# Moving the router's per-token loop into the joint attention pass of a fused graph layer

**Profiler page.** One profiled execution on the slowest core, in us unless ns is written; L12 is line 12 of the kernel. 1 busy time (PEld: TensorE's weight loads), 2 busy tenths in 40 slices (PEclk: granted clock), 3 DMA queues, 4 the chain that ended last, 5 costly groups with the idle time before them and its releaser, 6 DMA issues. The chain is left out here.

```text
span 3975.5 us, 62909 instructions
## 1 busy us (share of the span) xinstructions
PE 3282.7 (83%) x21812; PEld 2607.8 (66%) x21813; DVE 1939.0 (49%) x4487; ACT 1128.3 (28%) x2419; POOL 1533.0 (39%) x1514
## 2 busy tenths in 40 slices
PE   7966889889888879999899985888888888669950
PEld 7964666666666558899799984454555554459950
DVE  4843555555555645444422224555554544543347
ACT  2332333333333323333312212222222221313321
POOL 1334565665655500000000006655655553223347
PEclk9987999999999979999899996999989988569975
DMA  5646676777777555444566637676766663646777
GB/s 198 220 166 198 215 230 211 222 224 217 221 216 219 168 162 152 133 134 139 151 123 87 87 66 255 214 223 220 223 217 206 220 211 98 214 158 237 243 234 271
DMA packets 276411, 755.64 MB, mean 190 GB/s; under 512 B 86636, under 2 KB 99647, under 8 KB 272903
## 3 DMA queue, kind: packets, MB, share of 16 engines
q0 software_dynamic: 97216, 385.59, 32.2%
q1 hardware_dynamic: 178886, 366.15, 31.3%
HBM read 676.48 MB, written 167.42 MB: 212 GB/s over the span
## 5 line engine op out<-in xcount | busy, mean ns | idle before, releaser
L938 POOL DMA_INDIRECT k_rows<-tab,k_pick x576 | 584.7, 1015 | 421.7 <-PE k_num L1393 214.0
L2192 POOL DMA_INDIRECT m_rows<-tab,a_e x460 | 479.5, 1042 | 377.1 <-PE m_out L2537 207.0
L1393 PE MATMUL k_num<-k_rows,k_wt 128*32 128x385 f32 (+1 forms) x3200 | 341.1, 496 | 66.7 <-issue 49.0
L143 PE MATMUL g_prod<-g_w_hi,g_h_h 128*128 128x384 f32 x768 | 258.6, 337 | 11.2 <-DVE g_h_l L1803 11.2
L1393 PEld LDWEIGHTS k_num<-k_rows,k_wt 128*32 128x32 f32 x3200 | 108.3, 110 | 230.5 <-issue 198.0
L145 PE MATMUL g_prod<-g_w_hi,g_h_l 128*128 128x384 f32 x768 | 258.0, 336 | 0.0
L144 PE MATMUL g_prod<-g_w_lo,g_h_h 128*128 128x384 f32 x768 | 258.0, 336 | 0.0
L1655 PE MATMUL f_prod<-f_a_h,f_w_hi 128*128 128x512 f32 (+1 forms) x672 | 254.3, 378 | 2.0 <-DVE f_w_lo L1598 2.0
L1657 PE MATMUL f_prod<-f_a_h,f_w_lo 128*128 128x512 f32 (+1 forms) x672 | 246.9, 367 | 0.0
L1656 PE MATMUL f_prod<-f_a_l,f_w_hi 128*128 128x512 f32 (+1 forms) x672 | 246.7, 367 | 0.0
L2517 PE MATMUL m_pj<-a_w,m_at 128*128 128x384 f32 x600 | 233.5, 544 | 14.2 <-DVE m_x L2302 10.7
(11 more groups left out here) (372 smaller groups left out, 7611.8 us busy)
## 6 DMA issues: line engine op xcount, KB each, us to landing
agg<-k_outb SPq DMA_DIRECT2D x100, 384.0 KB
f_a_in<-agg SPq DMA_DIRECT2D x100, 384.0 KB, 7.4
g_h<-h SPq DMA_DIRECT2D x25, 1024.0 KB, 12.1
ys<-e_y SPq DMA_DIRECT2D x56, 384.0 KB
h<-f_e SPq DMA_DIRECT2D x16, 1024.0 KB, 5.1
tab<-q_xn SPq DMA_DIRECT2D x25, 388.5 KB, 5.5
tab<-g_row SPq DMA_DIRECT2D x25, 385.5 KB, 4.3
m_own<-tab SPq DMA_DIRECT2D x25, 385.5 KB
```

The source lines that it names most:

```text
L143: pe.matmul(out, x_hi[k], w_hi[k], start=(k == 0), stop=False)
L938: pool.indirect_dma_start(rows[:, place(u, n), :], None, dram["tab1"], at, bounds_check=bound, oob_is_err=False).then_inc(rows_in[i], 16)
L1393: mm = pe.matmul(num[i][o, 0:n], wt[u % 2][:, v, o], rows[:, place(u, 2 * (half + v) + g), a:a + n], start=(v == 0), stop=(v == 1), tile_p ...
L2192: pool.indirect_dma_start(rows[:, place(h, c) + k, :], None, tab, at, bounds_check=bound, oob_is_err=False).then_inc(rows_in[h % 2], 16)
```

**Old kernel.**

| | before |
|---|---|
| time, median of 3 | 3534.2 us |
| span of the profiled execution, its own time | 3975.5 us |
| TensorE matmul busy | 3282.7 us, 83% |
| VectorE busy | 1939.0 us, 49% |
| ScalarE busy | 1128.3 us, 28% |
| GpSimd busy | 1533.0 us, 39% |
| DMA, mean over the span | 190 GB/s |

**Computes.**

```python
xn = layernorm(x)
x = x + gnn(xn, edge_index) + performer_attention(xn)     # "joint pass": second gnn layer + attention
# experts
xn = layernorm(x)                                         # no gain, no bias
logits = xn @ Wr + br                                     # 768 x 8
gate, idx = top2(softmax(logits)), renormalised
out = sum over the 2 experts of gate * (gelu(xn @ W1[e] + b1[e]) @ W2[e] + b2[e])
x = x + layernorm(out) * ln_g + ln_b                      # ln_b is added to x ahead of time: "shifted residual"
```

**Patch.** The loop over tokens leaves `phase_route`. Its steps run inside the joint pass, one to three tiles behind it: VectorE takes the moments, norms the tile and adds `ln_b`; GpSimd takes the reciprocal root; TensorE transposes into the two banks of the row sums and multiplies by the router's weights in the projection's bank; the joint loop has two more turns at its end. The joint pass stores the normed tile and the shifted residual instead of `x2`, and the logits stay in SBUF. The ring has 32 blocks instead of 36. The loads and splits of the second expert weights now stand beside the chain on all tokens, through six staging buffers, ten splits of sixteen on GpSimd; the list products have twelve spot buffers instead of four. The experts' pass no longer handles the residual, and ten residual tiles instead of six are loaded ahead of the combination. The old loop remains as a branch for inputs with long edge lists, which this input does not take.

```diff
-REST = 6
+REST = 10
...
-    RING = 36
+    RING = 32
...
                 def store(t):
                     if merged:
-                        sp.wait_ge(out_done, t + 1)
+                        sp.wait_ge(xn_done, t + 1)
+                        sp.dma_start(dram["xn2"][t * P:(t + 1) * P, :], xn[:, :]).then_inc(xn_out, 16)
+                        sp.wait_ge(xs_done, t + 1)
                     else:
                         sp.wait_ge(res_done, 2 * t + 2)
-                    sp.dma_start(dram["x2" if merged else "res"][t * P:(t + 1) * P, :], x[t % XR][:, :]).then_inc(stored[t % XR], 16)
+                    sp.dma_start(dram["xs" if merged else "res"][t * P:(t + 1) * P, :], x[t % XR][:, :]).then_inc(stored[t % XR], 16)
...
+                    if merged and t >= 2:
+                        layernorm_rstd(pool, mv, vps, rstd, keep["ln_eps"], keep["minus_half"], mean_done, vps_done, rstd_done, t - 2)
+                if merged:
+                    for t in (NT - 2, NT - 1):
+                        layernorm_rstd(pool, mv, vps, rstd, keep["ln_eps"], keep["minus_half"], mean_done, vps_done, rstd_done, t)
...
+                def norm_turned(u):
+                    act.wait_ge(xn_turned, 2 * u + 1)
+                    if u:
+                        act.wait_ge(part_full, u)
+                    act.activation(xt[:, 0:3, :].rearrange("p k n -> p (k n)"), out_b[0][:, 0:384], ACT.Copy).then_inc(xta_done, 1)
+
+                def parts_out(u):
+                    act.wait_ge(part_full, u + 1)
+                    if u:
+                        act.wait_ge(log_full, u)
+                    act.activation(lt[:, :], pj[:, 0:P], ACT.Copy).then_inc(lt_done, 1)
...
+                        if merged and t >= 3 and g == 0:
+                            parts_out(t - 3)
+                        if merged and 2 <= t < NT + 2 and g == 5:
+                            norm_turned(t - 2)
...
+                def moments(u):
+                    for i in range(2):
+                        dve.bn_stats(st[:, i, :], x[u % XR][:, i * (D // 2):(i + 1) * (D // 2)]).then_inc(st_done, 1)
+                    dve.wait_ge(st_done, 2 * u + 2)
+                    if u:
+                        dve.wait_ge(xn_done, u)
+                    dve.bn_aggr(mv[:, :], st[:, :, :]).then_inc(mean_done, 1)
+
+                def normed(u):
+                    dve.wait_ge(rstd_done, u + 1)
+                    if u:
+                        dve.wait_ge(xn_out, 16 * u)
+                        dve.wait_ge(xn_turned, 2 * u)
+                    dve.tensor_scalar(xn[:, :], x[u % XR][:, :], mv[:, 0:1], rstd[:, 0:1], ALU.subtract, ALU.mult).then_inc(xn_done, 1)
+
+                def shifted(u):
+                    if u == 0:
+                        dve.wait_ge(shift_in, 16)
+                    dve.wait_ge(xn_done, u + 1)
+                    dve.tensor_tensor(x[u % XR][:, :], x[u % XR][:, :], shift[:, :], ALU.add).then_inc(xs_done, 1)
+
+                def norm_turned(u):
+                    dve.wait_ge(xn_turned, 2 * u + 2)
+                    if u:
+                        dve.wait_ge(part_full, u)
+                    dve.tensor_copy(xt[:, 3:6, :].rearrange("p k n -> p (k n)"), out_b[1][:, 0:384]).then_inc(xtd_done, 1)
+
+                def logits_out(u):
+                    dve.wait_ge(log_full, u + 1)
+                    dve.tensor_copy(keep["logits"][:, u, :], pj[:, 0:NEXP]).then_inc(log_done, 1)
...
+                        if merged and 2 <= t < NT + 2 and g == 3:
+                            normed(t - 2)
+                        if merged and t >= 3 and g == 1:
+                            logits_out(t - 3)
...
+                        if merged and 2 <= t < NT + 2 and g == 4:
+                            shifted(t - 2)
+                        if merged and 2 <= t < NT + 2 and g == 5:
+                            norm_turned(t - 2)
...
+                        dve.wait_ge(out_done, t)
+                        moments(t - 1)
...
+                        if h >= 2:
+                            pe.wait_ge(xta_done, h - 1)
+                            pe.wait_ge(xtd_done, h - 1)
...
+                def norm_turns(u):
+                    pe.wait_ge(xn_done, u + 1)
+                    pe.wait_ge(acc_done, 2 * min(u + 2, NT))
+                    for i in range(2):
+                        for j in range(3):
+                            k = 3 * i + j
+                            mm = pe.transpose(out_b[i][:, j * P:(j + 1) * P], xn[:, k * P:(k + 1) * P], keep["ident"][:, :])
+                        mm.then_inc(xn_turned, 1)
+
+                def route_parts(u):
+                    if u == 0:
+                        pe.wait_ge(wr_in, 32)
+                    else:
+                        pe.wait_ge(log_done, u)
+                    pe.wait_ge(xta_done, u + 1)
+                    pe.wait_ge(xtd_done, u + 1)
+                    pe.wait_ge(res_done, 2 * min(u + 2, NT))
+                    for k in range(KC):
+                        q = k % 4
+                        mm = pe.matmul(pj[32 * q:32 * q + 32, 0:P], wr[:, k, :], xt[:, k, :], start=(k < 4),
+                                       stop=(k + 4 >= KC), tile_position=(0, 32 * q), skip_group_check=True)
+                    mm.then_inc(part_full, 1)
+
+                def route_logits(u):
+                    pe.wait_ge(lt_done, u + 1)
+                    pe.matmul(pj[:, 0:NEXP], lt[:, :], quarters[:, :], start=True, stop=True).then_inc(log_full, 1)
...
+                        if merged and t >= 3 and g == 0:
+                            route_parts(t - 3)
+                        if merged and t >= 3 and g == 1:
+                            route_logits(t - 3)
+                        if merged and 2 <= t < NT + 2 and g == 5:
+                            norm_turns(t - 2)
...
-    XR, S, PAD, LP, WT = 3, 3, 16, 4, 64
+    S, PAD, LP, WT, NS, LOWS = 6, 16, 4, 64, 12, 10
...
+            with sp.If(general(sp)):
...
+            for dst_, src_ in ((br, "br"), (ramp, "expert_ramp"), (iota, "row_ids")):
+                sp.dma_start(dst_[:, :], io[src_].partition_broadcast(P)).then_inc(c_in, 16)
+            for dst_, src_ in ((ids, "token_ids"), (tri, "below"), (ones, "all_ones"), (folds, "folds")):
+                sp.dma_start(dst_[:, :], io[src_]).then_inc(c_in, 16)
+            sp.dma_start(moe["b1"][:, :], io["eb1"].partition_broadcast(P)).then_inc(c_in, 16)
+            for n in range(S):
+                load_down(n)
             for k in range(KC):
                 sp.dma_start(moe["w1"][:, k, :], io["eW1"][k * P:(k + 1) * P, :]).then_inc(w_in, 16)
+            for n in range(S, len(JOBS)):
+                load_down(n)
...
+            for n in range(LOWS):
+                e, c = JOBS[n]
+                pool.wait_ge(hi_done, n + 1)
+                o = w2_h[:, c, e * D:(e + 1) * D]
+                pool.tensor_tensor(w2_l[:, c, e * D:(e + 1) * D], stage[n % S][:, :], o.bitcast(F32), ALU.subtract).then_inc(lo_done, 1)
...
+            def down_high(n):
+                e, c = JOBS[n]
+                act.wait_ge(staged[n % S], 32 * (n // S + 1))
+                act.activation(w2_h[:, c, e * D:(e + 1) * D], stage[n % S][:, :], ACT.Copy).then_inc(hi_done, 1)
+
+            for n in range(S):
+                down_high(n)
             act.wait_ge(gap_done, 1)
             act.activation(second[:, :], second[:, :], ACT.Exp).then_inc(exp_done, 1)
+            for n in range(S, len(JOBS)):
+                down_high(n)
...
-            dve.wait_ge(log_full, NT)
...
-            then(dve.tensor_tensor(lg[:, :, :], logit_b[:, 0:NT * NEXP].rearrange("p (t e) -> p t e", e=NEXP), every(br[:, :]), ALU.add))
+            then(dve.tensor_tensor(lg[:, :, :], keep["logits"][:, :, :], every(br[:, :]), ALU.add))
...
+                if n % 8 == 7 and LOWS + n // 8 < len(JOBS):
+                    down_low(LOWS + n // 8)
...
-                t, odd = j // 2, j % 2
-                if t < NT and not odd:
-                    load_xs(t)
-                if 1 <= t <= NT and odd:
-                    store_xs(t - 1)
...
-                t = j // 2 - 2
-                if j % 2 and 0 <= t < NT:
-                    if t == 0:
-                        pool.wait_ge(shift_in, 16)
-                    pool.wait_ge(xs_in[t % SR], 16 * (t // SR + 1))
-                    pool.tensor_tensor(xs[t % SR][:, :], xs[t % SR][:, :], shift[:, :], ALU.add).then_inc(xs_done, 1)
```

More of the change, by code:

```diff
@@ L1435, in setup @@
     keep["blk_in"] = s.stack.enter_context(nc.semaphore("blk_in"))
+    keep["logits"] = s.sb("logits", [P, NT, NEXP])
     keep["minus_half"] = s.sb("minus_half", [P, 1])
@@ L2251, in _ @@
                     exps(0, g)
-                for t in range(NT + 1):
+                for t in range(NT + 3 if merged else NT + 1):
                     for g in range(6):
@@ L2446, in _ @@
                             edge_maxima(t)
-                        if merged and t >= 1 and g == 4:
```

(140 more changed lines are left out.)

104 lines of the change are left out of this document (40 added, 64 removed).

**Estimate beforehand.** It took the router's block as latency-bound and the joint pass as not slack, with TensorE's added work mostly adding. Sum: 3534 - 73 (router) + 60 (joint pass) + 3 (drain) - 4 (residual tiles) = 3520 us, range 3470 to 3580 us.

**After the run.** New time over old: 1.0085, so slower.

| | before | after |
|---|---|---|
| time, median of 4 | 3533.9 us | 3562.8 us |
| ratio to before, 95% interval | | 1.0085 (1.0071 to 1.0100) |

The kernel became slower by 0.85%, about 29 us. It lies inside the range of 3470 to 3580 us, but on the other side of no change than was forecast.

What follows compares the result with a forecast made beforehand.

Steps and rivals of the forecast that it cites:

- the cost of the joint pass: Joint pass, not slack: the router's work moved there adds 2.4 us a tile over 25 tiles, 60 us.
- TensorE's added products: Joint pass: six transposes at 1.4 us a tile and seven small products at 1.0 us, mostly adding in TensorE's fixed order.
- the ring: Joint pass, rival: four more gathers waiting, 4.2 us a tile in full, 105 us, kernel 3565 us; slower overall had chance 0.38.
- VectorE's added work: Joint pass: statistics of 1.0 us a tile, plus norm and copies, counted at none because half of VectorE's time is idle.
- The saving behind the joint pass: Router's block, between joint pass and experts: 94 us removed less 21 us for weight loads, 73 us saved before the drain.
- The router's loop of 94 us: Router's block, first load to first operation on all logits: 94.2 us, latency-bound, removed; the 42.3 us chain behind it stays.
- 21 us for the weights: Beside the chain: loading the second expert weights, 4.8 MB at 230 GB/s, no longer hidden in the router's loop, counted in full.
- the drain: End of the joint pass: a longer drain, estimated to add 3 us.
- The residual tiles kept ahead: Ahead of the combination: four more residual tiles loaded early, estimated to gain 4 us.

**Why the prediction was wrong.**

**Main cause.** The change made room in SBUF by cutting the ring of gathered blocks from 36 to 32. Done alone, in the kernel before, this cut took 61 us more (ratio 1.0177, 1.0153 to 1.0202), and its profile has the joint pass 51.4 us longer; given back in the changed kernel without the router's products, with the tile normed in place, it took 1.7% away again (from 1.0074 to 0.9901). What the change saved behind the joint pass, 64.8 us, was more than paid back by the joint pass, which is 94.5 us longer, and over half of that is the ring.

**The step that failed is the cost of the joint pass.** The prediction priced it as TensorE's added products, 2.4 us a tile or 60 us, which were mostly to add; it left the ring out of the sum and counted VectorE's added work at nothing. Measured were 94.5 us, or 32.50 - 28.57 = 3.9 us a tile (rows of the kernel before are here from a second profile of it, of an execution of 3534.8 us), and TensorE's products are not what is paid.

**The ring was a rival in the prediction and should have been a term.** It was named as the way to lose, with four more gathers, 4.2 us a tile, showing in full. The mechanism of that rival was right: with 32 blocks eight gathers instead of four follow the first sums of the tile before. Its size was not: with the ring cut alone a tile took 30.71 instead of 28.57 us, 2.1 us more. The four gathers delay the last rows by 5.2 us, since they start 1.30 us apart (1.00 us each and 0.30 us between), but before the cut the last gather ended 7.2 us ahead of the edge logits, and what the landing of the rows left of that took up part of the delay. That this rival's 3565 us lies next to the measured 3562.8 us is luck: half of the ring's 4.2 us is missing, and other work in the loop made up for it. The check would have been to follow one turn of the loop in the timeline: first sums, gathers, landing, edge logits, column maxima, TensorE's products, next first sums.

**TensorE's work counted at 2.4 us a tile is worth nothing here.** Its transposes and products took 0.82 + 0.63 + 0.34 = 1.8 us in a tile. Without them and their copies the kernel took 3567.0 us (1.0074) against 1.0085 with them, so no gain shows. TensorE's busy share of 90% in the changed kernel did not mean that its added work adds: the engine waits in the loop for the column maxima, and with less work it waited longer (52.1 instead of 40.4 us in 400 us). That holds with 32 blocks; with 36 it was not measured.

**VectorE's work counted at nothing does cost.** Busy 68% of the joint pass before the change, it stands in the loop for one stretch, between the landing of the rows and the maxima, and the norm was put in front of that stretch. There it ran beside GpSimd's addition and took 1.98 us at the median instead of 0.68 us. One tile of the changed kernel (first gather behind the sums, GpSimd's addition, norm, edge logits, TensorE's first operation on the maxima, and the twelve products of the projection behind it):

```profile
2727.00 0.99 POOL L2209 DMA_INDIRECT m_rows<-tab,a_e  x1 [3.00 <-PE m_out L2622]
...
2737.97 1.81 POOL L2221 TENSOR_TENSOR m_x<-m_x,m_bias 128x768 f32<-128x768 f32 x1
2738.22 1.98 DVE L2476 TENSOR_SCALAR m_xn<-m_x,m_mv,m_rstd 128x768 f32<-128x768 f32 x1
...
2741.15 0.83 DVE L2409 SCALAR_TENSOR_TENSOR m_wt<-m_wt,m_rows 128x640 f32<-128x640 f32 x1
...
2745.01 0.33 PE L2606 MATMUL m_zbank<-keep_ident,m_zmax 128*128 128x128 f32 x1 [2.49 <-DVE m_zmax L2422]
2745.18 5.73 PE L2599 MATMUL m_pj<-a_w,m_at 128*128 128x384 f32 x12
```

The norm ends 0.42 us behind the addition, the edge logits use the rows at 2741.15, and TensorE waits. Moving that addition away brought the norm back to 0.68 us and gained about 29 us (ratio 1.0002, 0.9989 to 1.0014); moving the norm behind the edge logits gained only 0.4%, and VectorE then waited for rows, 12.1 us in 400 us. Of the 3.9 us a tile, 2.1 us are the ring's and 1.8 us come on top with the router's work in that loop.

**The longer wait also slows TensorE.** The twelve products above took 5.73 us, at a granted clock of 0.70 (third from the end in the window's row):

```profile
2745.00:2750.70 5.70, 5.69 (x13) 3.18 (x14) 4.79 (x14) 1.57 (x3) 4.48 (x5) 0.70 0.80 254
```

They stand on the loop, between the maxima and the next first sums. In the timelines of 23 tiles of each kernel they took 4.04 us every time before the change (mean wait ahead of them 0.68 us), 4.40 us on average with the ring cut alone (2.56 us), 5.46 us in the changed kernel (2.95 us) and 5.83 us in it without the router's products (3.10 us). So about 1.1 of the 1.8 us on top, and 0.4 of the ring's 2.1 us, pass as slower products behind a longer wait; no experiment held the clock apart from the wait.

**The saving behind the joint pass was about right in sum, by other terms.** The router's loop of 94 us was to go, less 21 us for the weights that it had hidden and 3 us for the drain: 70 us. Measured: 64.8 us. The loop was 3062.1 - 2967.2 = 94.9 us in the second profile. Given back were 30.1 us: 7.9 us between the joint pass and the router's first load, 10.7 us until the constants had landed, and 11.5 us because the chain on all tokens took 52.9 instead of 41.4 us. The 21 us were counted as load time; what shows is the first operation's wait for constants and VectorE slowed while GpSimd splits weights: the operation that masks the best expert took 1853 ns instead of 366.

**The residual tiles kept ahead** were counted at 4 us gained. The stretch behind the experts' last copy took 142.1 instead of 138.4 us; no gain shows.

**What to carry to other kernels.**

A buffer that is cut to make room is part of the change: find which refill waits for which release, and follow the loop from release to refill to use and back, before pricing the work that moves. In a loop that is set by such a cycle, the busy share of an engine tells neither what added work costs nor what removed work gains; only work on the cycle counts, even on an engine with idle time, and a wait in it can slow the work behind it. When elementwise work moves beside another engine's elementwise work, look for operations that run together.

**What the runs showed of the hardware.**

- VectorE's norm (a `tensor_scalar` on 128 x 768 in SBUF) took 0.68 us alone and 1.98 to 2.18 us when GpSimd's 1.8 us addition had just begun; with the addition moved the median was 678 ns. In two tiles it started 0.25 and 0.05 us behind the addition and ended 0.42 and 0.41 us behind the addition's end. The Trainium skill, "SBUF — State Buffer", section "Who interferes with whom", says of GpSimd and a VectorE operation in a 2-port mode that "Whoever issues first gets the shared pair for the whole instruction; the other fully blocks"; the two ends in the trace agree.
- A short wait cost TensorE twice. After a wait of 4.12 us for the maxima in a tile of the changed kernel, the twelve products behind it took 5.30 us against 4.04 us behind a wait of 0.62 us before. The windows over that stretch, the changed kernel and then the kernel before (granted clock third from the end):

```profile
2712.30:2717.80 5.50, 5.41 (x14) 3.09 (x14) 4.87 (x15) 1.57 (x3) 4.28 (x5) 0.74 0.79 226
```

```profile
2722.30:2727.60 5.30, 5.27 (x25) 3.64 (x26) 4.55 (x14) 2.11 (x5) 4.08 (x5) 1.00 0.96 346
```

A clock of 0.74 means that part of the stretch ran at 1.2 GHz. Not every such wait did this: in the changed kernel 16 of 23 tiles had slowed products, and others, one behind a wait of 2.57 us, took 4.04 us. Without the router's products one wait was 4.30 us, the clock 0.65, and the same twelve products took 6.06 us: that gives back part of what was left out.
